# Expert tiles: where the next tile's rows are transposed, and when the next expert's weights are split

### Which function is being tuned?

```python
# x: [16, 112, 256]; router_w [8, 256]; gate_w, up_w [8, 256, 512]; down_w [8, 512, 256]
x = x + tanh(g_xattn[0]) * xattn(layernorm(x), ctx_768, mask, Wq, Wk, Wv, Wo)
x = x + tanh(g_ffn[0]) * ffn(layernorm(x), router_w, gate_w, gate_b, up_w, up_b, down_w, down_b)

def ffn(x, ...):
    probs = softmax(xf @ router_w.T)
    topv, topi = top_k(probs, 2)
    probs = probs * mask_of(topi)
    probs = probs / (probs.sum(-1, keepdims=True) + 1e-09)
    g = einsum("nd,edf->nef", xf, gate_w) + gate_b
    u = einsum("nd,edf->nef", xf, up_w) + up_b
    expert_out = einsum("nef,efd->ned", silu(g) * u, down_w) + down_b
    return einsum("ne,ned->nd", probs, expert_out)
```

### What does the change do?

ScalarE, TensorE and VectorE treat the rows of tile c (transposes, `xH`, `xL`, slot weights) between the first and the second half of tile c-1, and no longer at the start of the step. ScalarE makes the high parts of the next expert's weights at the end of the step's second half, behind `hH`. VectorE makes the low parts of these weights one step later than the high parts: the gate's behind the first half of `hf`, the up's behind the second, the down's behind `hL`. No computation is added or left out. The helper functions are unchanged; the two that set the reloading are:

```diff
--- before.py
+++ after.py
@@ -1053,6 +1053,10 @@
 
             return isinstance(i, int) and UN * i + c + 1 < E
 
+        def arrived(i, c):
+
+            return isinstance(i, int) and 0 < UN * i + c < E
+
         def wait(eng, s, value):
 
             if not isinstance(value, int) or value > 0:
@@ -1167,20 +1171,20 @@
                 high(act, 1)
                 down_high(act, 0)
 
+                def rows_high(i, c):
+                    t, h, u = at(i, c)
+                    act.wait_ge(k_T, t + 1)
+                    wait(act, k_GU, FQ * (t - 1))
+                    act.activation(xH[:, u], bT[u][:, 0:DC * TS].rearrange("p (c s) -> p c s", c=DC), ACT.Copy,
+                                   scale=XS).then_inc(a_x, 1)
+
                 def step(i, c):
                     if isinstance(i, int) and UN * i + c == 1:
                         act.wait_ge(e_te, 1)
                     if has(i, c, 1):
                         e = expert(act, UN * i + c - 1)
-                    if has(i, c, 0):
-                        t, h, u = at(i, c)
-                        act.wait_ge(k_T, t + 1)
-                        wait(act, k_GU, FQ * (t - 1))
-                        act.activation(xH[:, u], bT[u][:, 0:DC * TS].rearrange("p (c s) -> p c s", c=DC), ACT.Copy,
-                                       scale=XS).then_inc(a_x, 1)
-                    if arriving(i, c):
-                        high(act, 2 * (UN * i + c + 1))
-                        high(act, 2 * (UN * i + c + 1) + 1)
+                    if has(i, c, 0) and not has(i, c, 1):
+                        rows_high(i, c)
                     if has(i, c, 1):
                         t, h, u = at(i, c - 1)
                         for f in range(FC):
@@ -1189,12 +1193,14 @@
                             act.activation(sg[:, f, :], bG[f // FB][:, TS * (f % FB):TS * (f % FB + 1)], ACT.Silu,
                                            bias=gb[:, bass.ds(e * FC + f, 1)], scale=inv[:, bass.ds(e, 1)]
                                            ).then_inc(a_s, 1)
-                            if f == FB - 1 and arriving(i, c):
-                                down_high(act, UN * i + c + 1)
+                            if f == FB - 1 and has(i, c, 0):
+                                rows_high(i, c)
                         act.wait_ge(v_h, FC * (t + 1))
                         wait(act, k_D, t - 1)
                         act.activation(hH[:, u], hf[:], ACT.Copy).then_inc(a_h, 1)
-                    elif arriving(i, c):
+                    if arriving(i, c):
+                        high(act, 2 * (UN * i + c + 1))
+                        high(act, 2 * (UN * i + c + 1) + 1)
                         down_high(act, UN * i + c + 1)
                     if has(i, c, 2):
                         t, h, u = at(i, c - 2)
@@ -1236,20 +1242,23 @@
 
                 kept = {}
 
+                def turn(i, c):
+                    t, h, u = at(i, c)
+                    x4, h4 = c % XR, i + c // XR
+                    pe.wait_ge(l_x[x4], 16 * TH * (h4 + 1))
+                    wait(pe, v_x, t - 1)
+                    for s in range(TH):
+                        for k in range(DC):
+                            mm = pe.transpose(bT[u][:, TS * k + 128 * s:TS * k + 128 * (s + 1)],
+                                              xt[:, x4, s, 128 * k:128 * (k + 1)], ident[:])
+                    mm.then_inc(k_T, 1)
+
                 def step(i, c):
                     if isinstance(i, int) and UN * i + c == 1:
                         pe.wait_ge(e_te, 1)
                     e1, e2 = two_experts(pe, i, c, kept)
-                    if has(i, c, 0):
-                        t, h, u = at(i, c)
-                        x4, h4 = c % XR, i + c // XR
-                        pe.wait_ge(l_x[x4], 16 * TH * (h4 + 1))
-                        wait(pe, v_x, t - 1)
-                        for s in range(TH):
-                            for k in range(DC):
-                                mm = pe.transpose(bT[u][:, TS * k + 128 * s:TS * k + 128 * (s + 1)],
-                                                  xt[:, x4, s, 128 * k:128 * (k + 1)], ident[:])
-                        mm.then_inc(k_T, 1)
+                    if has(i, c, 0) and not has(i, c, 1):
+                        turn(i, c)
                     if has(i, c, 1):
                         t, h, u = at(i, c - 1)
                         pe.wait_ge(v_x, t + 1)
@@ -1267,6 +1276,8 @@
                                                            w.rearrange("p o f -> p (o f)"), x[:, u, k, :],
                                                            start=(n == 0 and k == 0), stop=(n == 2 and k == DC - 1))
                             mm.then_inc(k_GU, 1)
+                            if q == 0 and has(i, c, 0):
+                                turn(i, c)
                     if has(i, c, 2):
                         t, h, u = at(i, c - 2)
                         pe.wait_ge(v_l, t + 1)
@@ -1398,26 +1409,26 @@
                 low(dve, 1)
                 down_low(dve, 0)
 
+                def rows_low(i, c):
+                    t, h, u = at(i, c)
+                    x4, h4 = c % XR, i + c // XR
+                    dve.wait_ge(a_x, t + 1)
+                    dve.scalar_tensor_tensor(out=xL[:, u], in0=bT[u][:, 0:DC * TS].rearrange("p (c s) -> p c s", c=DC),
+                                             scalar=XS, in1=xH[:, u], op0=ALU.mult, op1=ALU.subtract
+                                             ).then_inc(v_x, 1)
+                    dve.wait_ge(l_x[x4], 16 * TH * (h4 + 1))
+                    wait(dve, a_y, TH * (t - UN + 1))
+                    dve.tensor_tensor(both_w[:, c % UN], xt[:, x4, :, DIM:ROWW],
+                                      which[:, bass.ds(TH * t, TH), :], ALU.mult).then_inc(v_b, 1)
+                    dve.wait_ge(v_b, t + 1)
+                    dve.tensor_reduce(wt[:, c % UN, :], both_w[:, c % UN], AX.X, ALU.add).then_inc(v_w, 1)
+
                 kept = {}
 
                 def step(i, c):
                     e1, e2 = two_experts(dve, i, c, kept)
-                    if has(i, c, 0):
-                        t, h, u = at(i, c)
-                        x4, h4 = c % XR, i + c // XR
-                        dve.wait_ge(a_x, t + 1)
-                        dve.scalar_tensor_tensor(out=xL[:, u], in0=bT[u][:, 0:DC * TS].rearrange("p (c s) -> p c s", c=DC),
-                                                 scalar=XS, in1=xH[:, u], op0=ALU.mult, op1=ALU.subtract
-                                                 ).then_inc(v_x, 1)
-                        dve.wait_ge(l_x[x4], 16 * TH * (h4 + 1))
-                        wait(dve, a_y, TH * (t - UN + 1))
-                        dve.tensor_tensor(both_w[:, c % UN], xt[:, x4, :, DIM:ROWW],
-                                          which[:, bass.ds(TH * t, TH), :], ALU.mult).then_inc(v_b, 1)
-                        dve.wait_ge(v_b, t + 1)
-                        dve.tensor_reduce(wt[:, c % UN, :], both_w[:, c % UN], AX.X, ALU.add).then_inc(v_w, 1)
-                    if arriving(i, c):
-                        low(dve, 2 * (UN * i + c + 1))
-                        low(dve, 2 * (UN * i + c + 1) + 1)
+                    if has(i, c, 0) and not has(i, c, 1):
+                        rows_low(i, c)
                     if has(i, c, 1):
                         t, h, u = at(i, c - 1)
                         wait(dve, v_l, t)
@@ -1426,12 +1437,17 @@
                             dve.scalar_tensor_tensor(out=hf[:, f, :], in0=bU[f // FB][:, TS * (f % FB):TS * (f % FB + 1)],
                                                      scalar=ub[:, bass.ds(e1 * FC + f, 1)], in1=sg[:, f, :],
                                                      op0=ALU.add, op1=ALU.mult).then_inc(v_h, 1)
-                            if f == FB - 1 and arriving(i, c):
-                                down_low(dve, UN * i + c + 1)
+                            if f == FB - 1:
+                                if arrived(i, c):
+                                    low(dve, 2 * (UN * i + c))
+                                if has(i, c, 0):
+                                    rows_low(i, c)
+                        if arrived(i, c):
+                            low(dve, 2 * (UN * i + c) + 1)
                         dve.wait_ge(a_h, t + 1)
                         dve.tensor_tensor(hL[:, u], hf[:], f32(hH[:, u]), ALU.subtract).then_inc(v_l, 1)
-                    elif arriving(i, c):
-                        down_low(dve, UN * i + c + 1)
+                    if arrived(i, c):
+                        down_low(dve, UN * i + c)
                     if has(i, c, 2):
                         t, h, u = at(i, c - 2)
                         dve.wait_ge(k_D, t + 1)
```

### What does the profiler show before the change?

How to read it: one execution, slowest core, us unless ns; L and a number is a source line. 1 busy time by engine, 2 the same in 40 slices (tenths; PEclk the granted TensorE clock), 3 DMA queues, 4 the chain that set the end, 5 groups by cost and what they waited for, 6 DMA issues and landing times. The chain is left out here.

```text
span 608.9 us, 15105 instructions
## 1 busy us (share of the span) xinstructions
PE 490.3 (81%) x4723; PEld 439.5 (72%) x4724; DVE 429.1 (70%) x905; ACT 334.7 (55%) x623; POOL 293.8 (48%) x251
## 2 busy tenths in 40 slices
PE   2467698999999999999988832398889999999920
PEld 2356587888888888888877722287779999999920
DVE  1745578999998998999998858776876555454510
ACT  2231265766767766676765664376756555545410
POOL 9400365454556555456654620714646755565440
PEclk9997689999999999999998965599899999999985
DMA  8336744565546645654530349676544433443233
GB/s 196 89 90 172 158 114 110 158 177 163 128 119 147 177 93 160 170 119 120 130 84 19 100 150 291 215 238 189 122 88 63 71 55 60 68 63 58 27 38 126
DMA packets 68974, 74.88 MB, mean 123 GB/s; under 512 B 28696, under 2 KB 57200, under 8 KB 68736
## 3 DMA queue, kind: packets, MB, share of 16 engines
q1 hardware_dynamic: 60864, 63.22, 39.0%
q0 software_dynamic: 8064, 11.06, 11.2%
HBM read 42.51 MB, written 14.98 MB: 94 GB/s over the span
## 5 line engine op out<-in xcount | busy, mean ns | idle before, releaser
L343 POOL TENSOR_TENSOR PL<-PT 125x448 f16<-125x448 f32 x96 | 100.3, 1047 | 130.5 <-ACT PT L459 130.4
L723 DVE TENSOR_REDUCE mx<-bank 112x1 f32<-112x375 f32 x256 | 130.6, 542 | 26.3 <-PE bank L557 24.7
L459 ACT ACTIVATE PT<-bank 125x448 f32<-125x448 f32 x192 | 103.8, 544 | 79.3 <-PE bank L572 78.4
L1147 POOL DMA_INDIRECT acc_scr<-ys,slot_row x42 | 69.1, 1645 | 82.3 <-ACT ys L1204 73.3
L557 PE MATMUL bank<-KS,QS 97*112 97x376 f32 x256 | 90.1, 373 | 13.9 <-DVE mx L723 11.4
L572 PE MATMUL bank<-QS,KS 98*125 98x256 f32 x384 | 82.5, 299 | 3.9 <-DMA QS<-nm 2.8
L1266 PE MATMUL bank<-xH,GH 128*128 128x256 f16 x336 | 66.0, 279 | 6.4 <-ACT sg L1189 5.9
L572 PEld LDWEIGHTS bank<-QS,KS 98*125 98x125 f32 x384 | 65.3, 189 | 5.2 <-DMA QS<-nm 3.2
L1266 PE MATMUL bank<-xL,GH 128*128 128x256 f16 x336 | 65.7, 278 | 0.0
L1266 PE MATMUL bank<-xH,GL 128*128 128x256 f16 x336 | 65.5, 277 | 0.0
L557 PEld LDWEIGHTS bank<-KS,QS 97*112 97x112 f32 x256 | 45.3, 180 | 26.9 <-DVE mx L723 23.2
(11 more groups left out here) (212 smaller groups left out, 1083.5 us busy)
## 6 DMA issues: line engine op xcount, KB each, us to landing
KS<-kH SPq DMA_DIRECT2D x128, 94.0 KB, 2.2
KS<-kL SPq DMA_DIRECT2D x64, 94.0 KB, 2.1
QS<-q_scr SPq DMA_DIRECT2D x96, 56.0 KB
ctx_sb<-in_ctx SPq DMA_DIRECT2D x16, 281.2 KB
wsq<-in_L_ffn_gate_w SPq DMA_DIRECT2D x8, 512.0 KB, 3.7
wsq<-in_L_ffn_up_w SPq DMA_DIRECT2D x8, 512.0 KB, 4.4
w_raw<-in_L_ffn_gate_w SPq DMA_DIRECT2D x8, 512.0 KB, 6.6
w_raw<-in_L_ffn_up_w SPq DMA_DIRECT2D x8, 512.0 KB, 4.4
```

The source lines that it names most:

```text
L343: pool.tensor_tensor(PL[:, 2 * k:2 * k + 2, :, 0:N], PT[:, 2 * k:2 * k + 2, :, 0:N], PH[:, 2 * k:2 * k + 2, :, 0:N], ALU.subtract).then_in ...
L459: act.activation(PT[:, 2 * k:2 * k + 2, :, 0:N].rearrange("p a e i -> p (a e) i"), psST[k % 2][0:JP].rearrange("p (a i) -> p a i", i=NI)[: ...
L723: dve.tensor_reduce(mx[:, hd:hd + 1], psS[hd % 2][0:N, 0:M], AX.X, ALU.max).then_inc(v_max, 1)
L1147: pool.indirect_dma_start(acc_scr, bass.IndirectOffsetOnAxis(ap=slot[:, TH * t + k:TH * t + k + 1].bitcast(U32), axis=0), ys[:, u, k, :], ...
```

### How fast was the old version?

| | |
|---|---|
| median of 3 runs | 618.03 us (615.56 to 620.48) |
| profiled execution | 610.61 us, span 608.9 us |
| busy, whole span | TensorE 490.3 us (81%), VectorE 429.1 (70%), ScalarE 334.7 (55%), GpSimd 293.8 (48%) |
| TensorE busy, 20 us windows from 380 us | 9.99, 17.94, 17.89, 17.73, then 20.00 from 460 to 560 |
| granted clock of TensorE in the same windows | 0.58, 1.00, 0.91, 1.00, then 1.00 |
| one step around 440 us, ScalarE | `xH` 0.57, `GH` twice 2.17, `sg` twice 1.00, `DH` 1.05, `sg` twice 1.01, `hH` 1.06, `ys` 0.91 |
| the same step, VectorE | `xL` 0.69, two small ones 0.15 and 0.16, `GL` twice 2.48, `hf` twice 0.87, `DL` 1.21, `hf` twice 0.87, `hL` 1.23, `ys` 0.74 |
| TensorE's first tiles | transposes of tile 1 from 391.52 us, after a wait for its rows; gate and up of tile 0 from 392.63, of tile 7 from 460.91 |

### Faster or slower?

Slower: a run takes 0.52% more time than it did.

Over 26 runs each, in pairs on the same chips, the kernel took 614.13 us after the change and 611.7 us before it (the 618.03 us on top are the median of three of these runs). The ratio is 1.0052, with a 95% interval of 1.0027 to 1.0076: 3.2 us slower, between 1.7 and 4.6 us. The two medians lie only 2.4 us apart, because they take in every run, while each ratio here leaves out the executions in a second, slower state.

A forecast was written before the change was run, and what follows sets the result against it. It took the splitting steps' loop through ScalarE and VectorE to hold TensorE back. Gains of 4.5 us against losses of 5.4 us gave about +1 us: 619.0 us, 8 times in 10 between 614.5 and 623.5.

The forecast's parts named there:

- a step of 10.0 us instead of 10.7: Steps splitting the next expert's weights: each about 10.0 us instead of 10.7, some 3.5 us less over five to six.
- tile 0 also starts before the rows of tile 1 have landed, which gives at most 1 us more at the second SiLU: Entry to the expert tiles: the earlier start of tile 0 gains at most 1 us at the second SiLU.
- that is paid once, at the last of these steps: 3.4 us: Last splitting step: next tile's gate and up wait for a low part ending 5.95 us after the SiLU; costs 3.4 us.
- up to 2 us: Behind the last splitting step: the extra step of low parts costs up to 2 us.
- two terms of loss: End of the splitting steps: 3.4 us waiting for a low part and up to 2 us for the extra low step.
- The way to slower that was named: Splitting steps: late up weights land 2 us later, six steps lose 1.2 us each, kernel 626 us; slower by over 1%: 0.12.

### Why was the prediction wrong: direction and steps right, the wait at the wrong tile and the clock left out?

The prediction was 619.0 us from 618.03, 1 us slower, within 1%. Measured was 3.2 us slower (1.7 to 4.6), 614.13 us against 611.7: within 1%, but larger than forecast, and 0.4 us below the forecast range, which had been hung on three runs whose median lay 6 us above that of 26.

**The main cause.** VectorE now makes the low part of the next expert's up weights behind the second half of `hf`, and TensorE can't start the next tile without it. At the entry to the expert tiles there is no other work to cover that: TensorE stood still for 4.3 us before tile 1, its granted clock fell from 1.00 (2.4 GHz) to 0.50 (1.2 GHz), and the first half of tile 1 took 5.30 us where 24 such matmuls, started at full clock, take 2.8. Tile 1 started 1.3 us late and by the start of tile 2 the kernel was 4.1 us behind, and the shorter steps won only 2.9 us back. With the three low parts of expert 1 alone back at their old place, the kernel took 609.95 us, a ratio of 0.9985 to the kernel before (0.9953 to 1.0016) and no longer slower; that interval and the 1.0027 to 1.0076 of the changed kernel do not meet. (In the kernel before, the same fall ahead of tile 4 had cost nothing, because ScalarE held that loop; at tile 1 ScalarE itself had to wait for TensorE, 2.73 us, before the second tile's SiLU.) With the wait left alone and 34 matmuls without use put into it, the clock stayed at 1.00 and TensorE's stretch over the experts, from the first transposes to the last down products, fell from 198.0 to 195.2 us (196.1 before the change); its timed ratio, 1.0021 (0.9984 to 1.0059), is too wide to confirm that.

The wait itself is `pe.wait_ge(e_l, 2 * (t + 1))`: ahead of tile t TensorE waits for the low parts of expert t, whichever expert the tile's rows belong to, and only in the eight steps that are written out. Two experts for each of 1792 rows make 448 rows per expert on average, more than one tile of 256, so tile 1 may well have stood for weights that it did not use; no run here shows which expert it had.

**Right: a step of 10.0 us instead of 10.7.** The prediction had the second high part wait for the up weights until 7.2 us behind the first SiLU, and the step end at 10.0. In the trace that high part started 7.4, 7.6, 7.0 and 6.9 us behind the SiLU in the four steps that waited, and four steps took 40.0 us. Four steps between tile 2 and tile 6 gave 2.9 us; the prediction counted five to six and 3.5 us.

**Wrong: "tile 0 also starts before the rows of tile 1 have landed, which gives at most 1 us more at the second SiLU".** The first SiLU did come 2.7 us earlier (8.4 us behind the first transposes and not 11.2). The second tile's SiLU came at 19.9 us and not at 18.7: 1.1 us later. The gain was used up by the wait for the low part and by the half clock behind it, which the prediction had not put on the path.

**Wrong: "that is paid once, at the last of these steps: 3.4 us".** A late low part was taken as a shift that shows only when the splitting ends. It showed first where the splitting begins, since tile 1 is the first that waits for it, and it brought the clock down, a term that the sum did not have; with the pause filled, that term alone measured 2.2 us at tile 2 and 2.8 us over the whole stretch. Ahead of tiles 2 to 6 TensorE stood 0.3 to 1.65 us each, always until 0.2 us behind the end of an up low part, and kept its clock, in steps whose pace ScalarE's order set. The addition of "up to 2 us" for the extra low step behind the last one was not paid: tile 7 started at 463.75 us, right behind the down products, 0.7 us before the last up low part was done (463.22 + 1.27), since tile 7 is past the written-out steps and has no wait for a low part. That the forecast still had the right direction is in part luck: its two terms of loss, 5.4 us in all, stand at a place where nothing was paid, and 4.1 us were lost at another.

**The way to slower that was named** (a reload that lands 2 us later) was there, but small: ScalarE waited 2.2 us for up weights in all. With a fourth raw buffer the waits vanished, a step took 9.5 us, and TensorE's stretch was 1.4 us shorter than with three (614.17 us, a ratio of 1.0015, 0.9970 to 1.0059).

**The two halves of the change.** Moving the weights alone gave a ratio of 1.0121 and a stretch of 203.4 us, moving the rows alone 1.0069 and 197.8 us, both together 1.0052 and 198.0 us. So the move of the weights needs that of the rows; both together are not shown to be better than the rows alone. With the rows at the start of a step, `xL` stands ahead of the first low part, the reload starts later, ScalarE comes to it sooner and waits for it 8.0 us; with the weights at the start, the low rows stand between two halves of `hf`, where nothing hides them, and a step takes 11.1 us. The timed loss of the rows alone (4.2 us) is above the 1.7 us of its trace; part of that probably lies ahead of the experts, where that trace had a granted clock of 0.70 and not 0.94 from 300 to 360 us, but no run settles it.

The Trainium skill, "TensorE: Matmul & The Clock Gate", section "HAM oscillation — how this bites in real kernels", describes this course of things: waits between groups of matmuls take the array back to half rate, and the matmuls behind a wait pay for it. The traces here agree: 24 matmuls took 5.30 us behind the pause of 4.3 us, 4.39 us behind one of 2.25 us and 2.81 us behind the filled one. They do not agree for every wait: with the weights moved alone, a pause of 3.50 us was followed by 48 matmuls in 5.44 us, at full clock. The Trainium skill, "PSUM — Partial Sum Buffer", section "Engine vs sequencer instructions", says that the queues of ScalarE, VectorE and GpSimd are strict FIFO; by that rule a low part put behind `hf` can't start earlier even if its inputs are there, and the trace agrees: the up low part of expert 1 had its high part done by 393.1 us and started at 402.15.

### What carries over to other kernels?

When preparation for the next unit of work is moved later to shorten a loop, lay out the first pass as well as the steady one: there the engine that consumes it has nothing else to do, and the full wait shows. A pause of TensorE on the critical path can cost more than the delay of the next start, because the matmuls behind it may run at the lower clock (here 2.5 us on top of a start that came 1.3 us late); so keep the first unit's preparation where another engine was idle, and move only the later ones (here that took the loss away, and no gain over the kernel before is shown). A move that is costly alone can cost less beside another (stretches of 203.4 and 198.0 us here), and a gain in the steady step can hide a loss at the entry, so test a change in its parts before judging any of them.

### What did the runs show of the hardware that was not expected?

Pauses of nearly the same length went either way, and a longer one left the clock alone where a shorter one brought it down. In the kernel before, TensorE waited 1.88 us ahead of tile 3 and kept the clock at 1.00; it waited 1.98 us ahead of tile 4 and the clock fell (the kernel before, the timeline and then the windows of TensorE):

```profile
430.82 0.52 PE L1266 MATMUL bank<-xH,GH 128*128 128x256 f16 x2 [1.98 <-ACT sg L1189]
```

```profile
428.00:430.00 2.00, 0.83 (x8) 1.00 0.90 83
430.00:432.00 2.00, 1.18 (x7) 0.74 0.93 264
432.00:434.00 2.00, 2.00 (x11) 0.50 0.96 279
434.00:436.00 2.00, 2.00 (x19) 0.91 0.48 170
```

That fall cost nothing: the tiles started at 420.13, 430.82, 441.50 and 452.20 us, 10.7 us apart with or without it, since ScalarE's order held the loop. In the kernel after the fall was paid, as ScalarE then waited for TensorE ahead of the second tile's SiLU (2.73 us). In that kernel the pauses of later steps, 0.3 to 1.65 us, left the clock at 1.00. In the kernel with early low parts, after the pause of 2.25 us, the clock fell only when the matmuls had begun again, as its windows of TensorE show:

```profile
406.00:408.00 2.00, 0.59 (x6) 1.00 0.53 92
408.00:410.00 2.00, 1.16 (x10) 1.00 1.03 373
410.00:412.00 2.00, 2.00 (x12) 0.51 0.87 320
412.00:414.00 2.00, 2.00 (x13) 0.64 0.00 1
```

The drop can thus hit matmuls that are not the first behind the wait, and in the kernel after it lasted through 24 of them.

The longest pause that left the clock at 1.00 is in the kernel with the weights moved alone, ahead of tile 4 (timeline, then chain):

```profile
436.28 0.41 PE L1273 MATMUL bank<-xH,GH 128*128 128x256 f16 x2 [3.50 <-DVE GL L948]
```

```profile
436.28 5.44 PE bank L1273 x48
```

In the same trace the clock fell behind pauses of 3.41 us (ahead of tile 1) and 2.35 us (ahead of tile 6): 48 matmuls took 7.06 and 7.09 us there, and 5.44 us behind the pause of 3.50. So here the length of a pause alone does not tell whether the clock falls.

Work without use (34 matmuls, 3.7 us) in the place of a pause made the stretch 2.8 us shorter, in one trace.
